# Plain fp32 matmuls in place of passes on rounded halves in an eight-stage transformer kernel

### What does this kernel compute?

```python
x = L0_attn_x                                              # (4, 256, 512) fp32
for mixer, ffn in layers:                                  # written out for the four layers
    x = x + layernorm(mixer(layernorm(x)))
    x = x + layernorm(ffn(layernorm(x)))

# L0_attn: 32 query heads, 8 key/value heads of 128, RMS norm of q and k, ALiBi
q, k, v = x @ Wq.T, x @ Wk.T, x @ Wv.T
out = softmax(rmsnorm(q) @ rmsnorm(k).T / sqrt(128) + bias) @ v;  return out @ Wo.T
# L0_ffn: int8 weights, 512 -> 1376 -> 512
return (x @ gate_w.T * (x @ up_w.T)) @ down_w.T
# L1_attn: selective scan over the sequence, 16 states per channel
xp = x @ x_proj_w.T;  dt = softplus(xp[..., :16] @ dt_proj_w.T + dt_proj_b)
h = exp(dt * A) * h + dt * B * x;  y = (h * C).sum(states) + D * x
# L1_ffn: 4-bit weights looked up in a table per row
return x @ w_l.T + bias
# L2_attn: attention among the 32 heads of one token, heads of 16
q, k, v = x @ Wq.T + bq, x @ Wk.T + bk, x @ Wv.T + bv;  return attn(q, k, v) @ Wo.T + bo
# L2_ffn: linear layer and four routed rank-8 updates
return x @ W.T + b + (2 * softmax(x @ Wr.T) * (x @ A.T)) @ Bm
# L3_attn: latent attention, 32 heads, query latent 192, key/value latent 64, rotary part 64
c_q = x @ w_q_down;  c_kv = x @ w_kv_down;  k_rope = rope(x @ w_k_rope)
q_lat = (c_q @ w_q_up_nope) @ wuk;  q_rope = rope(c_q @ w_q_up_rope)
probs = softmax(causal((q_lat @ c_kv.T + q_rope @ k_rope.T) / sqrt(192)))
return ((probs @ c_kv) @ wuv.T) @ w_out
# L3_ffn: 16 experts of 128 (top 2 weighted, all computed) and a shared one of 512
act = silu(x @ Wg) * (x @ Wu);  return sum_e(combine[:, e] * act_e @ w_down_e) + shared(x)
```

### Which lines change?

All projections become one plain fp32 matmul each. The activations are kept as one transposed fp32 tile, which ScalarE (even tiles) and VectorE (odd tiles) copy out of the transposes. Weights go by DMA straight into the tiles that TensorE reads, and the splits of weights and activations are gone. The grouped attention holds two sets of weights and loads the next while one is in use; the mixer, the latent attention and the experts begin to load theirs during the norm ahead of them, the experts into a ring of six. In the latent attention the second part of the query weights has 64 rows, where it had 128 with the low half in the lower 64; ScalarE takes over one of the scalings of the probabilities and VectorE the copy of the outputs. The selective scan keeps its rounded row selection. The core of the diff:

```diff
-        self.x_hi = ctx.enter_context(nc.sbuf_tensor("x_hi", [P, KC, TOKENS], FP32R))
-        self.x_lo = ctx.enter_context(nc.sbuf_tensor("x_lo", [P, KC, TOKENS], FP32R))
+        self.x_t = ctx.enter_context(nc.sbuf_tensor("x_t", [P, KC, TOKENS], FP32))
...
-def split_matmul(nc, out, lhs, rhs, start, stop):
-
-    passes = [(0, 0)] + [(0, 1)] * (len(rhs) > 1) + [(1, 0)] * (len(lhs) > 1)
-    for n, (i, j) in enumerate(passes):
-        last = n == len(passes) - 1
-        ins = nc.tensor.matmul(out, lhs[i], rhs[j], start=start and n == 0, stop=stop and last)
-    return ins
...
-                for t in range(NT):
-                    dve.wait_ge(s["copied"], pres + t + 1)
-                    nc.vector.tensor_tensor(chip.x_lo[:, :, t * P:(t + 1) * P],
-                                            bank[t % 8][:].rearrange("p (k m) -> p k m", k=KC),
-                                            chip.x_hi[:, :, t * P:(t + 1) * P].bitcast(FP32), ALU.subtract)
+                for t in range(1, NT, 2):
+                    dve.wait_ge(s["transposed"], pres + t + 1)
+                    nc.vector.tensor_copy(chip.x_t[:, :, t * P:(t + 1) * P],
+                                          bank[t % 8][:].rearrange("p (k m) -> p k m", k=KC))
...
-            def copy_high(part):
-                for t in range(part * PART, (part + 1) * PART):
+            def copy_even(part):
+                for t in range(part * PART, (part + 1) * PART, 2):
                     act.wait_ge(s["transposed"], pres + t + 1)
-                    nc.scalar.activation(chip.x_hi[:, :, t * P:(t + 1) * P],
-                                         bank[t % 8][:].rearrange("p (k m) -> p k m", k=KC),
-                                         ACT.Copy).then_inc(s["copied"], 1)
+                    nc.scalar.activation(chip.x_t[:, :, t * P:(t + 1) * P],
+                                         bank[t % 8][:].rearrange("p (k m) -> p k m", k=KC), ACT.Copy)
...
-    stage = sb("weights", [P, QKV])
-    w_hi = sb("w_qkv_hi", [P, QKV], FP32R)
-    w_lo = sb("w_qkv_lo", [P, QKV], FP32R)
+    w = sb("w_qkv", [P, 2, QKV])
...
-        pool.wait_ge(S["w"], 16)
-        nc.gpsimd.tensor_copy(w_hi[:], stage[:]).then_inc(S["w_hi"], 1)
-        pool.wait_ge(S["w_hi"], 1)
-        nc.gpsimd.tensor_tensor(w_lo[:], stage[:], w_hi[:].bitcast(FP32), ALU.subtract).then_inc(S["w_lo"], 1)
...
             for g in range(GROUPS):
-                if g + 1 < GROUPS:
-                    sp.wait_ge(S["w_lo"], g + 1)
-                    if g:
-                        sp.wait_ge(S["wo_lo"], g)
-                    sp.dma_start(stage[:], d["Wqkv0"][g + 1]).then_inc(S["w"], 16)
-                    sp.wait_ge(S["w_lo"], g + 2)
-                else:
-                    sp.wait_ge(S["wo_lo"], g)
-                sp.dma_start(stage[:, 0:WO], d["Wo0"][g]).then_inc(S["w"], 16)
+                if g >= 2:
+                    sp.wait_ge(S["q_mm"], G * NH2 * (g - 1))
+                    sp.wait_ge(S["kv_mm"], NT * (g - 1))
+                if g:
+                    sp.dma_start(w[:, g % 2], d["Wqkv0"][g]).then_inc(S[f"w{g % 2}"], 16)
+                if g >= 2:
+                    sp.wait_ge(S["y_mm"], NT * (g - 1))
+                sp.dma_start(wo[:, g % 2], d["Wo0"][g]).then_inc(S[f"wo{g % 2}"], 16)
...
-            def squares(g, which):
-
-                for i in which:
+            def squares(g):
+
+                for i in range(G * NH2):
                     n = G * NH2 * g + i
                     pool.wait_ge(S["q_copied"], n + 1)
-                    if n:
-                        pool.wait_ge(S["q_sq"], n)
-                    q = q_t[:, g % 2, i // NH2, (i % NH2) * HALF:(i % NH2 + 1) * HALF]
-                    nc.gpsimd.tensor_tensor(q_sq[:], q, q, ALU.mult).then_inc(S["sq"], 1)
-                    pool.wait_ge(S["sq_hi"], n + 1)
                     if n >= 2:
                         pool.wait_ge(S["ssq"], n - 1)
-                    nc.gpsimd.tensor_tensor(q_sq_lo[:, n % 2, :], q_sq[:], q_sq_hi[:, n % 2, :].bitcast(FP32),
-                                            ALU.subtract).then_inc(S["q_sq"], 1)
-
-            squares(0, range(G * NH2))
-            qkv_low(1)
-            for g in range(GROUPS):
-                if g + 1 < GROUPS:
-                    biases(g + 1)
-                if g + 1 < GROUPS:
-                    squares(g + 1, (0,))
-                out_low(g)
-                if g + 1 < GROUPS:
-                    squares(g + 1, range(1, G * NH2))
-                if g + 2 < GROUPS:
-                    qkv_low(g + 2)
+                    q = q_t[:, g % 2, i // NH2, (i % NH2) * HALF:(i % NH2 + 1) * HALF]
+                    nc.gpsimd.tensor_tensor(q_sq[:, n % 2, :], q, q, ALU.mult).then_inc(S["q_sq"], 1)
+
+            squares(0)
+            for g in range(1, GROUPS):
+                biases(g)
+                squares(g)
...
-                            ins = split_matmul(nc, bank[t % 2][:, 0:2 * HD], (x_hi[:, c, tok], x_lo[:, c, tok]),
-                                               (key_value_weights(w_hi, c), key_value_weights(w_lo, c)),
-                                               c == 0, c == KC - 1)
+                            ins = nc.tensor.matmul(bank[t % 2][:, 0:2 * HD], x_t[:, c, tok], key_value_weights(g, c),
+                                                   start=(c == 0), stop=(c == KC - 1))
...
-                        ins = split_matmul(nc, bank[i % 2][:], (query_weights(w_hi, c, h),
-                                                                query_weights(w_lo, c, h)),
-                                           (x_hi[:, c, tok], x_lo[:, c, tok]), c == 0, c == KC - 1)
+                        ins = nc.tensor.matmul(bank[i % 2][:], query_weights(g, c, h), x_t[:, c, tok],
+                                               start=(c == 0), stop=(c == KC - 1))
...
-                split_matmul(nc, bank[2][0:G * NH2, :], (pick[:, i, :],),
-                             (q_sq_hi[:, n % 2, :], q_sq_lo[:, n % 2, :]), i == 0,
-                             i == G * NH2 - 1).then_inc(S["ssq"], 1)
+                nc.tensor.matmul(bank[2][0:G * NH2, :], pick[:, i, :], q_sq[:, n % 2, :], start=(i == 0),
+                                 stop=(i == G * NH2 - 1)).then_inc(S["ssq"], 1)
...
-                    ins = split_matmul(nc, bank[7][:], (o_hi[:, nb % 2, h, tok], o_lo[:, nb % 2, h, tok]),
-                                       (wo_hi[:, cols], wo_lo[:, cols]), h == 0, h == G - 1)
+                    ins = nc.tensor.matmul(bank[7][:], o_t[:, nb % 2, h, tok], wo[:, g % 2, cols], start=(h == 0),
+                                           stop=(h == G - 1))
...
-                dve.wait_ge(S["o_hi"], u + 1)
+                dve.wait_ge(S["pv"], u + 1)
                 if nb >= 2:
                     dve.wait_ge(S["y_mm"], 2 * (nb - 1))
-                nc.vector.tensor_tensor(o_lo[:, nb % 2, h, :], bank[6][:, 0:SEQ],
-                                        o_hi[:, nb % 2, h, :].bitcast(FP32), ALU.subtract).then_inc(
-                    S["o_copied"], 1)
+                nc.vector.tensor_copy(o_t[:, nb % 2, h, :], bank[6][:, 0:SEQ]).then_inc(S["o_copied"], 1)
...
-                            ins = split_matmul(nc, out[0:rows[i], :], (w[:, k, cols],),
-                                               (x_hi[:, k, tok], x_lo[:, k, tok]), k == 0, k == KC - 1)
+                            ins = nc.tensor.matmul(out[0:rows[i], :], w[:, k, cols], x_t[:, k, tok], start=(k == 0),
+                                                   stop=(k == KC - 1))
...
-                        a = (slice(0, rows[i]), i, slice(j * P, (j + 1) * P))
-                        ins = split_matmul(nc, bank[4 + j][:], (h_hi[a], h_lo[a]),
-                                           (down_w[0:rows[i], i, :],), i == 0, i == IC - 1)
+                            pe.wait_ge(S["hidden"], half * IC + i + 1)
+                        ins = nc.tensor.matmul(bank[4 + j][:], h[0:rows[i], i, j * P:(j + 1) * P],
+                                               down_w[0:rows[i], i, :], start=(i == 0), stop=(i == IC - 1))
...
-                        split_matmul(nc, bank[i][:], (x_hi[:, k, tok], x_lo[:, k, tok]),
-                                     (w_hi[:, i, k, :], w_lo[:, i, k, :]), k == 0, False)
+                        nc.tensor.matmul(bank[i][:], x_t[:, k, tok], w[:, i, k, :], start=(k == 0), stop=False)
...
-                        split_matmul(nc, b, (wq1_hi[:, h, :], wq1_lo[:, h, :]),
-                                     (cq1_hi[:, tok], cq1_lo[:, tok]), True, False)
-
-                        nc.tensor.matmul(b, wq2[:, h, :], cq2_hi[:, tok], start=False, stop=False)
-                        ins = nc.tensor.matmul(b, wq2[:, h, :], cq2_lo[:, tok], start=False, stop=True)
+                            pe.wait_ge(S["c"], 2 * NH2)
+                            pe.wait_ge(W_IN["rope"], 32)
```

(173 more changed lines are left out.)

412 lines of the change are left out of this document (110 added, 302 removed).

### What does the profiler show before the change?

How to read it: one execution, slowest core, us unless ns; L and a number is a source line. 1 busy time by engine, 2 the same in 40 slices (tenths; PEclk the granted TensorE clock), 3 DMA queues, 4 the chain that set the end, 5 groups by cost and what they waited for, 6 DMA issues and landing times. The chain is left out here.

```text
span 2575.9 us, 37506 instructions
## 1 busy us (share of the span) xinstructions
PE 2189.8 (85%) x13232; PEld 1656.1 (64%) x13232; DVE 1439.2 (56%) x3315; ACT 1161.8 (45%) x3028; POOL 948.6 (37%) x721
## 2 busy tenths in 40 slices
PE   6899999999986977777447875778999997999997
PEld 5687887888764763222245653447887875677775
DVE  3345444444454249999765555437899897422223
ACT  3565565565565237655533003215666666111112
POOL 4535234333301215666210001024555552555552
PEclk8999999999998988998767887779999998999999
DMA  2101001010004000000001000150000000322221
GB/s 86 42 17 41 26 17 42 25 42 17 17 1 145 25 6 1 0 1 0 7 17 50 3 3 19 71 197 1 1 2 1 1 1 1 125 88 86 86 86 58
DMA packets 20334, 93.66 MB, mean 36 GB/s; under 512 B 3314, under 2 KB 4338, under 8 KB 15778
## 3 DMA queue, kind: packets, MB, share of 16 engines
q1 hardware_dynamic: 20148, 91.26, 10.1%
HBM read 89.15 MB, written 2.10 MB: 35 GB/s over the span
## 5 line engine op out<-in xcount | busy, mean ns | idle before, releaser
L741 DVE TENSOR_TENSOR gqa_out_t_lo<-bank,gqa_out_t_hi 128x256 fp32r<-128x256 f32 x128 | 54.3, 425 | 306.6 <-ACT gqa_out_t_hi L643 306.6
L1114 PE MATMUL bank<-ssm_read_out,ident 128*128 128x512 f32 x256 | 155.4, 701 | 65.5 <-POOL ssm_read_out L1212 54.8
L1212 POOL TENSOR_TENSOR ssm_read_out<-ssm_state,ssm_c_row 128x512 f32<-128x512 f32 x128 | 167.4, 1308 | 94.6 <-DVE ssm_state L1313 91.0
L2474 POOL TENSOR_TENSOR moe_w_lo<-moe_weights,moe_w_hi 128x1536 fp32r<-128x1536 f32 x40 | 139.9, 3498 | 104.0 <-DVE moe_w_hi L2608 104.0
L629 ACT ACTIVATE gqa_scores<-gqa_scores,gqa_denominators 128x128 f32<-128x128 f32 (+1 forms) x256 | 102.7, 448 | 148.0 <-DVE gqa_denominators L733 148.0
L259 PE MATMUL bank<-ident,norm_normed 128*128 128x128 f32 x256 | 57.3, 412 | 120.3 <-ACT norm_normed L234 120.1
L400 POOL TENSOR_TENSOR gqa_q_sq<-gqa_q_t 128x512 f32<-128x512 f32 x64 | 66.7, 1042 | 249.0 <-ACT gqa_q_t L598 246.2
L1313 DVE TENSOR_TENSOR_SCAN ssm_state<-ssm_decay,bank 128x512 f32<-128x512 f32 x128 | 155.3, 1214 | 2.2 <-ACT ssm_decay L1196 1.6
L2315 POOL TENSOR_TENSOR mla_queries_t<-mla_queries_t,mla_rotated 64x256 f32<-64x256 f32 x128 | 92.8, 725 | 167.0 <-DVE mla_rotated L2360 167.0
L1114 PEld LDWEIGHTS bank<-ssm_read_out,ident 128*128 128x128 f32 x256 | 45.2, 208 | 139.3 <-POOL ssm_read_out L1212 114.5
L259 PEld LDWEIGHTS bank<-ident,norm_normed 128*128 128x128 f32 x256 | 50.2, 219 | 127.7 <-ACT norm_normed L234 117.6
(11 more groups left out here) (396 smaller groups left out, 6947.1 us busy)
## 6 DMA issues: line engine op xcount, KB each, us to landing
moe_weights<-in_w SPq DMA_DIRECT2D x40, 768.0 KB, 4.2
gqa_weights<-in_Wqkv SPq DMA_DIRECT2D x8, 1536.0 KB, 6.6
gqa_weights<-in_Wo SPq DMA_DIRECT2D x8, 1024.0 KB, 5.0
mla_w_out<-in_w_out SPq DMA_DIRECT2D x4, 1024.0 KB, 6.8
branch<-in_w_out SPq DMA_DIRECT2D x4, 1024.0 KB, 10.5
mix_w_qkv<-in_Wqkv SPq DMA_DIRECT2D x3, 1024.0 KB, 4.9
mla_w_q_up_t<-in_w_q_up_nope_t SPq DMA_DIRECT2D x2, 1536.0 KB, 8.4
ffn_down_int<-in_down SPq DMA_DIRECT2D x11, 256.0 KB, 2.7
```

What stands on the lines that cost most here:

```text
L1114: nc.tensor.matmul(bank[Y + i][:], ident[:], hc[:, u % READS, :], start=(n == 0), stop=(n == STATES - 1)).then_inc(S["y_mm"], 1)
L1212: nc.gpsimd.tensor_tensor(hc[:, u % READS, :], hs[:, u % SCANS, :], c_row[:, (u // 2) % CS, :], ALU.mult).then_inc(S["read"], 1)
L2474: nc.gpsimd.tensor_tensor(w_lo[:, n % RING], stage[:, n % STAGE], w_hi[:, n % RING].bitcast(FP32), ALU.subtract).then_inc(S["w_lo"], 1)
```

### How fast was the old version?

| | us |
|---|---|
| median of 3 runs | 2571.66 (2570.65 to 2572.02) |
| the profiled execution | 2577.68 |
| its span | 2575.9 |
| PE busy | 2189.8 (85%) |
| PE weight loads busy | 1656.1 (64%) |
| DVE busy | 1439.2 (56%) |
| ACT busy | 1161.8 (45%) |
| POOL busy | 948.6 (37%) |

### Faster or slower?

Slower: a run takes 13.3% more time than it did.

The changed kernel takes 2917.77 us (median of 4 runs, 2906.79 to 2920.69) against 2571.84 us: a ratio of 1.1332, 95% interval 1.1298 to 1.1366. It is 346 us slower. The profiled execution took 2920.69 us, its span is 2918.9 us.

What follows compares the result with a forecast made beforehand. TensorE was taken to set the pace over most of the span, busy 85% of it. 2572 + 398 for plain matmuls - 46 for vanished waits - 50 for other savings gave about 2875 us, between 2790 and 2940.

Steps and rivals of the forecast that it cites:

- the form of the matmul: On TensorE, plain fp32 products in place of rounded passes, priced by distances between starts, add about 398 us together.
- The spans of the records: Opposite case on TensorE: if record spans told the cost, the end would come near 2390 us; faster was given 0.04.
- only two passes were replaced: Int8 layer, squares, expert weights: 360 products at 0.86 us against 0.46 add 144 us.
- The removal of the splits: Gives back 46 us of grouped attention waits and 50 us for norm copies, unsplit weights, mixer and table layer.
- two waits that would vanish: Grouped attention: TensorE's waits of 28.5 us for the outputs' low half and 17.6 ahead of keys and values, credited 46 us.
- the term of the latent queries: Latent attention: 128 queries, two plain matmuls against five passes, 0.86 us against 0.60, add 33 us.

### Why was the prediction right, and where a term was too small?

The forecast was 2875 us, between 2790 and 2940, slower; the kernel took 2917.8 us, 346 us more than before. Its mechanism was right: one plain fp32 matmul holds TensorE longer than the passes that it replaces, and in four of the eight layers TensorE is the engine that everything waits for.

The two parts of the change were each made alone and together. With the latent queries at 128 rows in all four, the times are (2968.7 is one run, the others are medians). The two kernels in which only one part is changed time the work and compute other values: where the splits are kept under plain matmuls, nearly all low halves are made and not multiplied; where passes run without splits, they multiply a fixed tile in place of the weights that came by DMA.

| us | rounded passes | plain fp32 matmuls |
|---|---|---|
| splits kept | 2572.2 | 2968.7 |
| splits gone | 2468.3 | 2862.5 |

- **The main cause is the form of the matmul: +396.5 us with the splits kept, +394.2 us without them.** The forecast summed 398 us from the distance between starts: 0.86 us for a plain product of 512 columns against 0.69 us for three rounded passes, or 0.46 for two. The Trainium skill, page "FP8 and Floating Point Precision", section "TensorE Precision Notes", says that a true fp32 product takes four passes through the array; this trace comes near it, 0.86 us being 3.7 times the 0.23 us of one rounded pass.
- **The spans of the records would have misled.** A pass has a record of 0.39 us and a plain product two that cover 1.02 us, so by spans the plain form would have looked cheaper than three passes. Records overlap; the starts priced the change to within 1%. By stage they did less well, so part of that is errors that cancel: about 131 us by the same prices against 140 measured in the grouped attention, 106 against 99 to 103 in the int8 layer, 96 against 92 to 95 in the experts.
- **Where only two passes were replaced, the price is highest.** The int8 layer went from 132.1 to 234.5 us, 102 of the 346 us, in a stage of a twentieth of the span: its weights need no low half, so the change traded 0.46 for 0.86 us there.
- **The removal of the splits gives back 103.9 us with passes and 106.2 us with plain matmuls**; 96 were forecast. With plain matmuls, 48.6 us of it lie in the grouped attention (917.1 to 868.5 us), where TensorE had waited 28 us for VectorE to write the low half of the outputs and no longer does (0.7 us), and 23 us in the latent attention (526.0 to 503.0). The forecast credited 46 us to the grouped attention for two waits that would vanish; they fell by 37 only (28.1 to 0.7 and 17.8 to 8.2 us), and about 7 us more came from its first product, which starts 1.4 us behind the norm in place of 8.3. In the latent attention the first score matmul comes 67.2 us after the norm's transposes, with the splits 87.1 us after them. The int8 layer and the experts gave back 0.9 and 3.7 us: GpSimd's splits of the expert weights and hidden values, 188 us of work, ran beside TensorE. The other four layers and the norms gave back the remaining 30 us.
- **The step that failed is the term of the latent queries**, forecast at +33 us: two plain matmuls for five passes, priced as if both had 128 rows. The plain form did cost that (33 to 35 us by the latent attention's stretches, 492.6 to 526.0 and 468.4 to 503.0, of which its down projections are some 4 by the same prices), but the change also made the second matmul 64 rows high. With zero rows filling it up to 128 the kernel took 2862.5 us in place of 2917.8, so the 64 rows came with 55 us more: 45 are 0.35 us in each of 128 heads, and some 8, by estimate, are a longer stretch at half the granted clock where the heads begin (23.9 us against 3.4 in the profiled runs); that the row count causes this second part is not shown. Without the 55 us the forecast of 2875 would have been 12 us too high.

The parts add up: 2572 + 395 - 105 + 55 is 2917. What the changed form bought on the other engines (GpSimd from 949 to 516 us busy, VectorE from 1439 to 1262) lies mostly off the path, because TensorE waited for little of it.

### What carries over to other kernels?

Price a matmul by the distance between the starts of neighbours in a stream without waits, in the shape and type that it will have, and multiply by the counts; when other engines are freed at TensorE's expense, only their waits that TensorE stood in come back. A split that lets TensorE run passes in place of the plain product is worth keeping where it runs beside the matmuls, most of all where one operand is exact and two passes do: here the splits cost 104 to 106 us and the passes saved 394 to 397. A part of the contraction with fewer rows is not cheaper for that: try it filled up with zeros to the height of its neighbours.

### What did the hardware show that was not expected?

A switch of row count in a stream of matmuls costs time. Among matmuls of 128 rows, weight loads start beside the matmul ahead, and plain records of 256 columns start 0.216 us apart. Ahead of the 64-row matmul, between its two records and ahead of the 128-row transpose after it the median distances are 0.31, 0.32 and 0.31 us, and that transpose holds the engine 0.17 us in place of 0.11; in all 0.35 us per head (3.71 against 3.36 us), 128 times. At both changes of row count, from 128 to 64 and back, the load starts only with its own matmul, so it stands in that matmul's time; the second 64-row load starts 0.21 us ahead of its own matmul, beside the first. The kernel before has the same step in another type and height: in its experts two 16-row passes stand between 128-row ones, with starts 0.32, 0.34 and 0.31 us apart, where 128-row passes start 0.23 us apart. The Trainium skill, page "TensorE: Matmul & The Clock Gate", section "The mechanism", says in its list of what overlaps that a weight load overlaps a matmul in flight only where their row groups differ, and ahead of that list that a load into the background weight buffer is pulled ahead too. Here loads of 128 rows overlap matmuls of 128 rows, which the list alone would rule out, and it is the step to another row count that does not overlap. The measurement decides. Why the hardware does so no run here shows, nor was a kernel with 64 rows throughout tried.

The two parts of the change add almost without interaction: the form costs 396.5 us with the splits and 394.2 without them, a difference well inside the scatter of one kernel's runs (up to 14 us here), though longer products might have hidden some of the waits for the splits. In the grouped attention they did not: the wait for the low half of the outputs was 28.5 us with passes and 28.1 with plain matmuls, because it falls in the heads in which TensorE projects nothing and so has no longer product to run.
